# Router logits of a fused attention and expert kernel, computed on VectorE instead of TensorE

### Which function is being tuned?

```python
xn = _layernorm(x)
out = x + linear_attention(xn) + ffn(xn)

# ffn
x = xn + _attention(_rmsnorm(xn, g1), wq, wk, wv, wo)
xf = _rmsnorm(x, g2).reshape(-1, 256)        # 4096 tokens
probs = softmax(xf @ gate)                   # gate: 256 x 4, the router's logits
w, idx = top_k(probs, 2); w = w / sum(w)
x + sum over e of comb[:, e] * ((silu(xf @ w1[e]) * (xf @ w3[e])) @ w2[e])
```

### Which lines change?

The logits of a token tile are no longer a product on TensorE. The gate is laid out transposed in DRAM by the host, its four columns are loaded as rows of 256 on every partition (`GB`) and multiplied once by g2. Then for each token tile j and expert e one VectorE instruction multiplies a 128x256 piece of `r1` by a row of `GB` and sums it into one column of `lg`: sixteen per batch, each waiting for the one two before it, since two product tiles are used in turn. They stand after VectorE's loop over j, that is after the normalisation of the next batch and before the addition of the output. TensorE's eight transposes and its gate matmuls of each batch and ScalarE's two copies are gone. The load of the next batch's `r1` waits for the logits instead of the transposes, and stands behind two weight units in the DMA queue instead of before them.

```diff
@@ TensorE @@
-                if u in TURN_AFTER:
-                    pe_xf(pe, b, TURN_AFTER.index(u))
-                if u == GATE_AFTER:
-                    pe_gate(pe, b)
...
-        def pe_xf(pe, b, kt):
...
-            for j in range(NJ):
-                last = nc.tensor.transpose(ps[:, YB, j * P:(j + 1) * P], r1[:, j, kt * P:(kt + 1) * P], ident[:])
...
-        def pe_gate(pe, b):
...
-            for j in range(NJ):
-                for kt in range(KT):
-                    last = nc.tensor.matmul(ps[:, YB, j * NE:(j + 1) * NE], xfT[:, kt, j * P:(j + 1) * P], G[:, kt, :],
-                                            start=(kt == 0), stop=(kt == KT - 1))
@@ TensorE, pe_out @@
-                if e < B - 1:
-                    pe.wait_ge(lg_ready, e + 2)
+                if 0 < e < B - 1:
+                    pe.wait_ge(y_evac, 2 * e)
@@ ScalarE @@
-                    if (j, h) in ((1, 1), (2, 0)):
-                        act_xf(act, b, j - 1)
@@ VectorE, dve_part @@
-                    if h == 0 and j == NJ - 1:
-                        dve_logits(dve, b)
+                if j == 1 and first(b):
+                    dve_gate(dve)
...
+            dve_logits(dve, b)
             if n is None:
                 dve_choose(dve)
...
+        def dve_gate(dve):
+
+            dve.wait_ge(gb_loaded, 16 * 2)
+            nc.vector.tensor_tensor(GB, GB, prod[:, 0, :].unsqueeze(1).broadcast_to([P, NE, D]), ALU.mult).then_inc(gb_made, 1)
+
         def dve_logits(dve, b):
-            dve.wait_ge(gate_psum, b + 1)
-            nc.vector.tensor_copy(lg[:, b * NJ:(b + 1) * NJ, :],
-                                  ps[:, YB, 0:NJ * NE].rearrange("p (j e) -> p j e", e=NE)).then_inc(lg_ready, 1)
+            dve.wait_ge(xf_ready, b + 1)
+            if first(b):
+                dve.wait_ge(gb_made, 1)
+            for j in range(NJ):
+                for e in range(NE):
+                    i = NE * (NJ * b + j) + e
+                    if i >= 2:
+                        dve.wait_ge(lg_ready, i - 1)
+                    nc.vector.tensor_tensor_reduce(prod[:, i % 2, :], r1[:, j, :], GB[:, e, :], 1.0, 0.0, ALU.mult, ALU.add,
+                                                   lg[:, b * NJ + j, e:e + 1]).then_inc(lg_ready, 1)
@@ DMA queue @@
         def sync_load(sp, n):
             if not first(n):
                 sp.wait_ge(xf_stored, 16 * n)
-                sp.wait_ge(xt_psum, KT * n)
+                sp.wait_ge(lg_ready, NE * NJ * n)
...
-            if n is not None:
-                sync_load(sp, n)
-            else:
+            if n is None:
...
             sync_unit(sp, 4 * b)
             sync_unit(sp, 4 * b + 1)
             if n is not None:
+                sync_load(sp, n)
                 sync_r1(sp, n)
```

More of the change, by code:

```diff
@@ L856, in linear_attention @@
         lg = sb("lg", [P, NN, NE])
-        G = sb("G", [P, KT, NE])
-        graw = sb("graw", [P, KT, NE])
+        prod = sb("prod", [P, 2, D])
         g2c = sb("g2c", [P, KT])
@@ L878, in linear_attention @@
         QS = [sb(f"QS{i}", [P, NP_, S], F32R) for i in range(2)]
-        xfT = rt[:, 0:KT * S].rearrange("p (k t) -> p k t", k=KT)
+        GB = rt[:, 0:NE * D].rearrange("p (e d) -> p e d", d=D)
         raw = rt[:, KT * S:KT * S + HID]
@@ L970, in linear_attention @@
         gate_loaded = sem("gate_loaded")
-        gate_made = sem("gate_made")
+        gb_loaded = sem("gb_loaded")
+        gb_made = sem("gb_made")
         rc_loaded = sem("rc_loaded")
@@ L977, in linear_attention @@
         xf_ready = sem("xf_ready")
-        xt_psum = sem("xt_psum")
-        xt_evac = sem("xt_evac")
-        gate_psum = sem("gate_psum")
         lg_ready = sem("lg_ready")
@@ L1001, in linear_attention @@
         KV_AFTER = (5, 9, 13)
-        TURN_AFTER = (7, 9)
-        GATE_AFTER = 11
         NKW = NP_ // 2
@@ L1176, in pe_kv @@
             last.then_inc(kv_psum, 1)
-        def pe_xf(pe, b, kt):
[L1181 to L1186, removed]
-            else:
-                pe.wait_ge(xt_evac, KT * b + kt)
-            for j in range(NJ):
-                last = nc.tensor.transpose(ps[:, YB, j * P:(j + 1) * P], r1[:, j, kt * P:(kt + 1) * P], ident[:])
-            last.then_inc(xt_psum, 1)
-        def pe_gate(pe, b):
-            pe.wait_ge(xt_evac, KT * (b + 1))
-            if first(b):
-                pe.wait_ge(gate_made, 1)
-            for j in range(NJ):
-                for kt in range(KT):
-                    last = nc.tensor.matmul(ps[:, YB, j * NE:(j + 1) * NE], xfT[:, kt, j * P:(j + 1) * P], G[:, kt, :],
-                                            start=(kt == 0), stop=(kt == KT - 1))
-            last.then_inc(gate_psum, 1)
         def pe_totals(pe):
@@ L1286, in act_part @@
             act_unit(act, 4 * b + 3)
[L1288 to L1292, removed]
         def act_unit(act, k):
@@ L1537, in dve_choose @@
             s.start(0)
-            dve.wait_ge(lg_ready, B)
-            dve.wait_ge(gate_psum, B)
+            dve.wait_ge(lg_ready, NE * NJ * B)
             nc.vector.memset(over, 0.0)
@@ L1782, in _ @@
             sp.dma_start(g2c[:], g2.rearrange("(k p) -> p k", p=P), allow_slow_non_contiguous=True).then_inc(gate_loaded, 16)
-            sp.dma_start(graw[:], gate.rearrange("(k p) e -> p k e", p=P)).then_inc(gate_loaded, 16)
             sync_r1(sp, 0)
             sync_raw(sp, 0)
+            sp.dma_start(GB, gate.rearrange("(a e) d -> a e d", a=1).broadcast_to([P, NE, D])).then_inc(gb_loaded, 16)
+            sp.dma_start(prod[:, 0, :], g2.rearrange("(a d) -> a d", a=1).broadcast_to([P, D])).then_inc(gb_loaded, 16)
             sync_pads(sp)
@@ L1806, in _ @@
             act.wait_ge(zeros_ready, 2)
-            act.wait_ge(gate_loaded, 16 * 2)
+            act.wait_ge(gate_loaded, 16)
             program(act, act_part)
@@ L1853, in _ @@
                                   ).then_inc(sel_made, 1)
[L1854 to L1857, removed]
             dve.wait_ge(sel_made, 1)
@@ L2196 @@
         arrays[f"in_{n}"] = np.ascontiguousarray(inputs[n].T.reshape(NP_, P, D).transpose(1, 0, 2).reshape(P, NP_ * D))
+    arrays["in_L0_ffn_gate"] = np.ascontiguousarray(inputs["L0_ffn_gate"].T)
     arrays |= {f"in_{n}": a for n, a in constants().items()}
```

### What does the profiler show before the change?

The page is one execution under the profiler, slowest core; times in us unless marked ns, Lnnn a source line. Parts: engine busy times, 40 slices in busy tenths (PEclk is TensorE's granted clock), DMA queues, the critical chain, the costliest instruction groups (busy, mean ns, idle before and its releaser), DMA issues. The chain is left out here.

```text
span 1590.3 us, 27645 instructions
## 1 busy us (share of the span) xinstructions
PE 1461.3 (92%) x10056; PEld 1171.7 (74%) x10056; DVE 874.7 (55%) x2198; ACT 621.9 (39%) x1282; POOL 430.9 (27%) x336
## 2 busy tenths in 40 slices
PE   4889999999998699899999999976999999999997
PEld 4566676676655578787787888865888888888886
DVE  4788777878751565655655546583333333333332
ACT  5135554554565143423334223211333333433332
POOL 3310011101001324524335333111333333333332
PEclk8899999999999799999999999978999999999999
DMA  4925425533720452534434312314822222222222
GB/s 137 230 56 108 89 60 96 109 63 59 186 82 14 127 185 89 149 94 141 127 100 143 99 61 60 80 67 147 274 38 41 34 41 36 39 37 38 41 34 27
DMA packets 97265, 144.64 MB, mean 91 GB/s; under 512 B 12288, under 2 KB 63488, under 8 KB 95856
## 3 DMA queue, kind: packets, MB, share of 16 engines
q1 hardware_dynamic: 77312, 109.06, 25.7%
q0 software_dynamic: 19824, 33.83, 11.0%
HBM read 82.91 MB, written 59.38 MB: 89 GB/s over the span
## 5 line engine op out<-in xcount | busy, mean ns | idle before, releaser
L1955 PE MATMUL ps<-W,xT 128*128 x1206 | 319.0, 400 | 1.1 <-DMA W<-w_scratch 1.1
L575 ACT ACTIVATE prob<-ps 128x512 f32<-128x512 f32 x320 | 188.2, 600 | 170.7 <-PE ps L497 167.2
L1955 PEld LDWEIGHTS ps<-W,xT 128*128 128x128 f32 x1206 | 214.3, 190 | 36.6 <-issue 1.7
L2051 DVE TENSOR_TENSOR h<-sl,ps 128x256 f32<-128x256 f32 x201 | 84.5, 421 | 277.5 <-ACT sl L2021 277.5
L1930 POOL DMA_INDIRECT out<-yo,qs x67 | 106.3, 1587 | 300.2 <-ACT yo L2033 285.5
L463 PE MATMUL ps<-kp,qs 128*128 128x512 f32 (+3 forms) x512 | 172.2, 388 | 8.5 <-DVE maxs L665 7.5
L2021 ACT ACTIVATE sl<-ps 128x256 f32<-128x256 f32 x201 | 77.0, 383 | 243.2 <-PE ps L1955 243.2
L665 DVE CUSTOM_DVE_ANT_0 ps<-ps,causal 128x512 f32<-128x512 f32 (+1 forms) x256 | 155.9, 639 | 24.1 <-PE ps L463 23.2
L463 PEld LDWEIGHTS ps<-kp,qs 128*128 128x128 f32 x512 | 92.1, 199 | 65.3 <-issue 24.6
L491 PE MATMUL ps<-qs,kp 128*128 128x512 f32 (+3 forms) x512 | 137.3, 333 | 1.4 <-DMA qs<-negT 1.4
L105 PE MATMUL ps<-W,hT 128*128 x402 | 129.7, 323 | 0.0
(11 more groups left out here) (248 smaller groups left out, 3225.9 us busy)
## 6 DMA issues: line engine op xcount, KB each, us to landing
W<-w_scratch SPq DMA_DIRECT2D x72, 256.0 KB, 6.0
qs<-qk_scratch SPq DMA_DIRECT2D x96, 128.0 KB
rt<-in_L_ffn_w SPq DMA_DIRECT2D x24, 384.0 KB, 4.2
w_scratch<-whi SPq DMA_DIRECT2D x24, 384.0 KB, 3.6
w_scratch<-wlo SPq DMA_DIRECT2D x24, 384.0 KB, 2.8
qk_scratch<-qk SPq DMA_DIRECT2D x16, 512.0 KB, 5.5
kp<-qk_scratch SPq DMA_DIRECT2D x96, 64.0 KB
x_sb<-in_L_attn_x POOLq DMA_DIRECT2D x8, 512.0 KB, 4.5
```

The costliest lines, as they stand in the source:

```text
L575: nc.scalar.activation(o, w, ACT.Exp, scale=HD ** -0.5).then_inc(exp_done, 1)
L1955: last = nc.tensor.matmul(ps[:, HB + s % 3, :], l, r, start=(n == 0), stop=(n == 5))
L2051: nc.vector.tensor_tensor(h32[s % 2], sl[s % 2], ps[:, HB + s % 3, 256:512], ALU.mult).then_inc(h_ready, 1)
```

### What were the times without the change?

| | before |
|---|---|
| median of 3 runs | 1594.58 us (1591.58 to 1596.11) |
| the profiled execution's own time | 1592.1 us |
| its span in the trace | 1590.3 us |
| TensorE matmul busy | 1461.3 us (92%) |
| VectorE busy | 874.7 us (55%) |
| ScalarE busy | 621.9 us (39%) |
| GpSimd busy | 430.9 us (27%) |
| mean granted TensorE clock | 0.969 |
| 780 to 845 us, about one batch of the second stage: TensorE, VectorE, ScalarE, GpSimd busy | 61.84, 37.63, 22.27, 26.03 us |
| 975 to 1060 us, the last batch: the same | 71.28, 59.04, 22.96, 19.61 us |

### What was expected?

The prediction took TensorE, working back to back, to bound the linear attention. From 1594.6 us it took 17 us of freed TensorE time and added 2 and 4 us, giving about 1583 us, range 1573 to 1593.

### What happened to the run time?

Faster: a run takes 0.74% less time than it did.

The changed kernel takes 1581.53 us in the median (1581.1 to 1586.83, five runs) against 1592.91 us before (1591.58 to 1596.11, five runs). The ratio is 0.9926, with a 95% interval of 0.9914 to 0.9938: 11.4 us faster.

What follows compares the result with a forecast made beforehand.

Steps and rivals of the forecast that it cites:

- the first step of the prediction: In the linear attention of the eight batches, TensorE is the limit, working back to back; one batch takes about 65 us.
- The rival, that the new order of the DMA queue brings the gain: DMA order experiment: weight loads no longer wait behind the transposes; about 1583 to 1587 us; no chance given.
- The price: TensorE issue time removed per batch, for eight transposes and the gate's sixteen matmuls: 2.5 us.
- only 2.2 us of its 2.5: Per batch on TensorE: the first transposes give nothing before a ScalarE wait in some batches, so 2.2 us count.
- In most batches they fit and cost nothing: VectorE's sixteen sums, 0.38 us each, 6 us together, fit the 7.25 us idle before the output's addition.
- The 2 us taken off for a drawn-out normalisation: On VectorE: GpSimd's work may lengthen the normalisation and take some of the sums' room; 2 us subtracted in all.
- The multiplication of the gate's rows by g2: Added work, done once: about 1.2 us, mostly hidden.
- The term for the last batch: Only 1.88 us are idle there, so about 4 of the sums' 6 us delay the choice of experts and output.
- 17 - 2 - 4 = 11 us: Whole kernel: about 17 us freed on TensorE over eight batches, less 2 for normalisation, less 4 in the last batch.
- the losses that it named beyond the 17 us: The 2 us for a drawn-out normalisation and the 4 us of delay in the last batch.

### Why was the prediction right, and where its terms were off?

The forecast was 1583 us (1573 to 1593), faster with a chance of 0.77. Measured were 1581.5 us, 11.4 us less than before.

**The main cause: TensorE sets the pace of the linear attention, and about 2.6 us of issue time per batch were taken off it.** This was the first step of the prediction and it held. With the transposes and the gate's products put back on TensorE, and everything else of the change left in, the kernel took 1596.3 us: the whole gain was gone, and batches 1 to 7 took 447.5 us, as they did before (448.1 us), against 438.0 us in the changed kernel. The rival, that the new order of the DMA queue brings the gain, fell: that order alone gave 1591.7 us against 1593.0 us, a ratio of 0.9986 whose interval includes 1. The price was nearly right too, read as the distance between starts and not as the matmuls' durations. The prediction had 2.5 us per batch; from the first product of key and value unit 7 to that of unit 12, where all the removed work stood, TensorE needs 11.98 us before and 9.39 us after in the batches 6 and 7, which have no wait there: 2.6 us. The prediction then counted only 2.2 us of its 2.5, because the first four transposes stand before a wait for ScalarE in some batches. That held as well: TensorE's nine waits for ScalarE's copies of values are 14.3 us together before and 16.8 us after, so 2.5 us of the time freed went into longer waits.

**"In most batches they fit and cost nothing" held, with little to spare.** Each sum was estimated at 0.38 us and started every 0.346 us, 5.5 us for sixteen, in the place where VectorE had idled 7.25 us. With the sums cut to an eighth of their length, batch 6 changed from 59.59 to 59.43 us. The 2 us taken off for a drawn-out normalisation were not needed: one took 3.88 us, its output's addition came with no wait left, and TensorE, which needs that bank only after two query products, did not wait. The multiplication of the gate's rows by g2 took 1.9 us and not 1.2, once, and no wait of TensorE followed it.

**The term for the last batch was mis-sized: 4 us predicted, about 0.9 us measured.** With the short sums batch 7 took 59.0 us instead of 59.9; with TensorE's old work back on top of the sums it took 62.5 us against 61.5 us before the change. The prediction compared the sums with the 1.88 us idle before the output's addition alone. In the same chain VectorE had waited 2.97 us for ScalarE's exponentials, because ScalarE, in its order, first had to copy the last value unit (from 1002.89 us) and made them at 1003.37 us. After the change they are asked for when that copy is long done, and the wait was 0.38 us, so 2.6 us of the delay vanished there. TensorE waited 0.70 us for the choice.

**Two costs were not in the sum.** The first is batch 0, which the prediction counted like the others. It has no earlier batch whose output TensorE could make meanwhile, so TensorE goes straight from the last value unit to the queries. VectorE is still at the sums: its clearing of the first query tile is late (0.96 us of TensorE's waiting), and the load of the next r, which now stands behind the sums, keeps VectorE and then TensorE waiting. The timeline of VectorE after the change:

```profile
571.43 1.23 DVE L1349 TENSOR_TENSOR r<-r,xn 128x1024 f32<-128x1024 f32 x1 [2.75 <-DMA r<-y_scratch]
```

and that of TensorE, with the two waits in brackets:

```profile
568.13 0.50 PE L105 MATMUL ps<-xnT,WQ 128*128 128x512 f32 x1 [0.96 <-DVE qf L1406]
...
573.26 1.06 PE L1114 MATMUL ps<-ident,qs 128*128 128x128 f32 x8 [2.07 <-DVE kss L1426]
```

Those 3.0 us eat the 2.6 us freed there. With the short sums both waits were gone and the batch took 3.6 us less.

The second is TensorE's clock. In the middle of batches 2 to 5 TensorE waits for a copy by ScalarE, and ScalarE waits for a weight load. ScalarE's wait in batch 4, before and then after:

```profile
792.85 0.83 ACT L1307 CAST whi<-rt 128x768 fp32r<-128x768 f32 x1 [7.29 <-DMA rt<-in_L_ffn_w]
...
790.19 0.83 ACT L1267 CAST whi<-rt 128x768 fp32r<-128x768 f32 x1 [7.47 <-DMA rt<-in_L_ffn_w]
```

TensorE's share of the path got shorter by the first four transposes, that load did not, so TensorE's wait grew from 1.91 to 2.52 us in this batch, from 2.03 to 2.61 us in batch 3, and from 2.26 to 3.31 us in batch 2, where ScalarE could also start only 6.5 us after the load's issue, against 5.9 us before:

```profile
664.10 0.79 PE L105 MATMUL ps<-WK,xnT 128*128 128x512 f32 x1 [3.31 <-ACT va L1216]
```

Behind the waits of the batches 2 and 4 the granted clock now fell to half, 1.2 GHz, for some microseconds, and it did so in batch 1 behind the 2.07 us wait of batch 0. In batch 5 the wait was as long before the change (2.64 us, 2.61 after) and the clock fell in both kernels. What the falls cost can be read from the distance between the first products of the units 8 and 10: 4.63 us in batch 3, where the clock stayed up (729.06 to 733.69 us), against 7.33, 6.20 and 6.22 us in batches 2, 4 and 5 (from 664.10, 792.08 and 856.91 us). With the 1.2 us that batch 1 got back in the kernel with the short sums that is 7.1 us, against 1.6 us before the change (6.58 us in batch 5, 5.02 us in batch 4): 5.5 us more. With the wait filled by 24 transposes that do nothing, the clock stayed at full speed in batches 2 to 5, the four took 251.9 instead of 258.7 us, and the kernel 1577.6 instead of 1581.5 us.

**The sum, with measured terms:** 20.8 us freed (eight times 2.6), less 2.5 for longer waits for ScalarE, less 3.0 in batch 0, less 5.5 for the clock, less 0.9 in the last batch, is 8.9 us. The traces show 9.7 us from the first key product of batch 0 to the transposes of batch 7 (486.2 against 476.5 us), so 0.8 us stay unexplained; 0.6 us more lie behind that stretch and 0.5 us ahead of it, together the 10.7 us of the span but for rounding. The prediction had 17 - 2 - 4 = 11 us. Its mechanism was right, but that the total came out so close is partly luck: the losses that it named beyond the 17 us were 5.1 us too large (6 against 0.9), and it lacked 8.5 us of losses that it did not name, the waits of batch 0 and the clock.

The Trainium skill, page "TensorE: Matmul & The Clock Gate", section "Wait — 56ns, not 53.3ns?", gives for back-to-back matmuls of 512 columns 426.7 ns from start to start at the low clock and about 215.7 ns at the high one. The trace agrees at the low clock, 0.42 us (793.21 to 793.63) behind the wait. At full clock it has 0.23 us (801.07 to 801.30), a little more than the Trainium skill's figure, and the measured distance is the one used above.

### What carries over to other kernels?

Work taken off the engine that sets the pace pays by the distance between starts, but only up to the next thing that the engine then waits for; look for those waits in the rows, and look at the granted clock behind each of them, since a longer wait can cost more in slow matmuls than it grew by: 1.6 us in batch 4, where the wait grew by 0.6 us. A block of work put into another engine's idle time should be checked against the first and the last turn of the loop too: their idle time is not that of the middle. Where TensorE must wait a few microseconds in an otherwise dense stage, work without use in the wait can be worth trying.

### What was not expected of the hardware?

TensorE's clock fell behind waits as short as these: 2.07 us at 573.26 and 2.52 us at 792.08, in both cases after dense work. It was not strict: a wait of 2.61 us at 729.06 in the same run was followed by none, and in the run with sums over 32 features one of 2.45 us was followed by a fall and one of 2.53 us was not. With TensorE's old work put back, a wait of 2.15 us at 578.79, in the place of the one of 2.07 us, was followed by none. So the rows show waits that were followed by a fall, not a rule for them.

VectorE's sum of products of two fp32 tiles took 0.415 us for 256 columns and 0.190 us for 32 (medians of 128), which is 1.0 ns per column ((0.415 - 0.190) / 224) and 0.16 us besides. The first sum of the last batch took 1.42 us, and it started 0.14 us after a GpSimd instruction of 1.28 us. On VectorE's timeline:

```profile
988.37 1.42 DVE L1490 CUSTOM_DVE_ANT_0 prod<-r,rt 128x256 f32<-128x256 f32 x1
```

and on GpSimd's timeline:

```profile
988.23 1.28 POOL L1687 TENSOR_TENSOR QS<-qs,QS 128x512 fp32r<-128x512 f32 x1 [0.70 <-ACT QS L1202]
```

The Trainium skill, page "SBUF — State Buffer", section "SBUF: two separate sides", says that VectorE with two SBUF inputs and a GpSimd instruction that reads SBUF share a pair of ports as an exclusive lock, held for the whole instruction, so that the one that comes second waits. By that rule the sum waits until 989.51 us. The trace roughly agrees: the sum ends at 989.79 us, 0.28 us later, and the next, with GpSimd idle, takes 0.42 us. It happened to one sum of 128.
